# A Mamba-2 mixer: the gate product on VectorE, a shorter norm chain, and 24 unread matmuls ahead of a state update

## The edit

The gate product moves from GpSimd to VectorE, behind the mixing product of the next chunk. The skip product moves to ScalarE, as a scaled copy for each of the eight row groups and each pair of chunks. The Newton rounds go from four to three, in the mixer and in the feed-forward part. One tile moves ahead of TensorE's wait for the variance; the spread matmul writes another bank (`pS`); the product with the norm, the fp16 split and the output projection go by halves; ScalarE's order of gates and splits in the tail changes. In the third chunk TensorE runs 24 matmuls whose result nothing reads, between a tile and the state matmuls.

```diff
+WARM = 24
-NLINK = 13
+NLINK = 10
@@ tensor
+        def warm(s):
+            pe.wait_ge(s_e, 1 + s * 2 * NC + 2 * NC)
+            for k in range(WARM):
+                nc.tensor.matmul(pE[0][:, 0:TH], w["in_h"][:, k % KD, 0:P], xt_h[:, k % KD, 0:TH], start=True, stop=True)
...
-        def rsqrt_rows(s, proj):
-            if proj:
-                pe.wait_ge(s_gc, 1 + (s + 2) * 3)
-            pe.wait_ge(s_ms, 1 + s + 1)
+        def rsqrt_rows(s):
+            pe.wait_ge(s_state, 1 + (s + 1) * 2 * NC)
             pe.wait_ge(s_diag, 1 + s * NT + NT)
-            last = nc.tensor.matmul(pM[:, 0:T], ones[:], diag[:].rearrange("p t n -> p (t n)"), start=True, stop=True)
+            last = nc.tensor.matmul(pS[:, 0:T], ones[:], diag[:].rearrange("p t n -> p (t n)"), start=True, stop=True)
...
         def out_proj(s, t, half):
-            pe.wait_ge(s_yl[t], 1 + s + 1)
-            pe.wait_ge(s_yh, 1 + s * NT + t + 1)
+            pe.wait_ge(s_yl[t], 1 + 2 * s + half + 1)
+            pe.wait_ge(s_yh, 1 + 2 * s * NT + 2 * t + half + 1)
...
                     scan_y(s, c)
                     for k in tiles[0:1]:
                         tile(s + 1, k)
+                    if proj and c == 2:
+                        warm(s)
                     next_state(s, par, c)
...
             square_sums(s, proj)
             if proj:
+                tile(s + 1, IN_TAIL[2])
                 wait_dt_b_g(s + 1)
-                tile(s + 1, IN_TAIL[2])
+                x_pair(s + 1, 1 - par, 0, 0)
                 dt_b_g(s + 1, 1 - par)
-                x_pair(s + 1, 1 - par, 0, 0)
-            rsqrt_rows(s, proj)
+            rsqrt_rows(s)
@@ scalar
+        def skip(s, par, pair):
+            ps = slice(pair * P, (pair + 1) * P)
+            act.wait_ge(s_xp, 1 + s * NC + 2 * pair + 2)
+            for j in range(JT):
+                last = act.activation(xT[par][:, j, ps], xT[par][:, j, ps], ACT.Copy, scale=d_skip[:, j:j + 1])
+            last.then_inc(s_xd, 1)
+
+        def y_hi(s, par, t):
+            for half in range(2):
+                js = slice(half * JT // 2, (half + 1) * JT // 2)
+                act.wait_ge(s_yn, 1 + 2 * s * NT + 2 * t + half + 1)
+                act.activation(y_h[t][:, js, :], xT[par][:, js, t * P:(t + 1) * P], ACT.Copy).then_inc(s_yh, 1)
...
+            y_hi(s, par, 0)
+            if proj:
                 gate_in(s + 1, other, IN_TAIL[3] - NCONV)
-            for t in range(NT):
-                act.wait_ge(s_yn, 1 + s * NT + t + 1)
-                act.activation(y_h[t], xT[par][:, :, t * P:(t + 1) * P], ACT.Copy).then_inc(s_yh, 1)
-                if proj:
-                    gate_in(s + 1, other, JT - 2 + t)
+            y_hi(s, par, 1)
+            if proj:
+                gate_in(s + 1, other, IN_TAIL[4] - NCONV)
+                gate_in(s + 1, other, IN_TAIL[5] - NCONV)
             if proj:
                 decays(s + 1, 0)
+                skip(s + 1, other, 0)
                 decays(s + 1, 1)
...
             if proj:
+                skip(s + 1, other, 1)
                 decays(s + 1, 3)
@@ gpsimd
             for c in range(NC):
-                if c == 0:
-                    skip(s, par, 0)
-                gated(s, par, c)
-                if c + 1 < NC:
-                    skip(s, par, c + 1)
-                if c > 0:
-                    sum_squares(s, c - 1)
-            sum_squares(s, NC - 1)
+                sum_squares(s, c)
...
-            pool.tensor_tensor(y_l[1], xT[par][:, :, P:2 * P], y_h[1], ALU.subtract).then_inc(s_yl[1], 1)
+            for half in range(2):
+                js = slice(half * JT // 2, (half + 1) * JT // 2)
+                pool.wait_ge(s_yh, 1 + 2 * s * NT + 2 + half + 1)
+                pool.tensor_tensor(y_l[1][:, js, :], xT[par][:, js, P:2 * P], y_h[1][:, js, :],
+                                   ALU.subtract).then_inc(s_yl[1], 1)
@@ vector
-            for i in range(4):
+            for i in range(3):
...
+        def gated(s, par, c):
+            cs = slice(c * CHUNK, (c + 1) * CHUNK)
+            dve.wait_ge(s_ya, 1 + s * NC + c + 1)
+            dve.wait_ge(s_free, 1 + (s + 1) * NPROJ)
+            dve.tensor_tensor(xT[par][:, :, cs], xT[par][:, :, cs], gate[par][:, :, cs], ALU.mult).then_inc(s_y, 1)
...
                 if c < NC - 1:
                     mix(s, par, c + 1)
+                gated(s, par, c)
                 if proj and c == 1:
                     dt_parts(s + 1, 1 - par)
...
             dve.wait_ge(s_rb, 1 + s + 1)
-            for t in range(NT):
...
+            y_norm(par, 0)
+            for half in range(2):
+                js = slice(half * JT // 2, (half + 1) * JT // 2)
+                dve.wait_ge(s_yh, 1 + 2 * s * NT + half + 1)
+                dve.tensor_tensor(y_l[0][:, js, :], xT[par][:, js, 0:P], y_h[0][:, js, :],
+                                  ALU.subtract).then_inc(s_yl[0], 1)
+            if proj:
+                x_dt(s + 1, 1 - par, 0, 0)
+            y_norm(par, 1)
...
-NNEWTON = 15
+NNEWTON = 12
```

More of the change, by code:

```diff
@@ L597, in step @@
                 silu(s + 1, other, 0)
-                act.wait_ge(s_yl[0], 1 + s)
-                act.wait_ge(s_yl[1], 1 + s)
+                act.wait_ge(s_yl[0], 1 + 2 * s)
+                act.wait_ge(s_yl[1], 1 + 2 * s)
             for c in range(1, NC):
@@ L689, in scalar @@
         act.wait_ge(s_olo, JT)
+        act.wait_ge(s_rest, 48)
         decays(0, 0, first=True)
+        skip(0, 0, 0)
         decays(0, 1, first=True)
@@ L695, in scalar @@
         decays(0, 2, first=True)
+        skip(0, 0, 1)
         decays(0, 3, first=True)
@@ L699, in gpsimd @@
     def gpsimd(pool, head):
[L700 to L712, removed]
         def normalise(b):
@@ L744, in step @@
                 normalise(s + 2)
-            pool.wait_ge(s_yh, 1 + s * NT + 2)
-            pool.tensor_tensor(y_l[1], xT[par][:, :, P:2 * P], y_h[1], ALU.subtract).then_inc(s_yl[1], 1)
+            for half in range(2):
[3 more added lines that the diff above has]
+                                   ALU.subtract).then_inc(s_yl[1], 1)
         used = [0]
@@ L820, in rsqrt @@
                 ins = dve.scalar_tensor_tensor(rs[:], b, 1.5, rs[:], ALU.add, ALU.mult)
-                if i < 3:
+                if i < 2:
                     link(ins)
@@ L913, in add_skip, with y_norm @@
             dve.wait_ge(s_yp, 1 + s * NC + c + 1)
-            dve.wait_ge(s_xd, 1 + s * NC + c + 1)
+            dve.wait_ge(s_xd, 1 + s * (NC // 2) + c // 2 + 1)
             dve.tensor_tensor(xT[par][:, :, cs], pY[:, :].rearrange("p (j l) -> p j l", j=JT), xT[par][:, :, cs],
                               ALU.add).then_inc(s_ya, 1)
+        def gated(s, par, c):
[3 more added lines that the diff above has]
+            dve.tensor_tensor(xT[par][:, :, cs], xT[par][:, :, cs], gate[par][:, :, cs], ALU.mult).then_inc(s_y, 1)
+        def y_norm(par, t):
+            ts = slice(t * P, (t + 1) * P)
+            for half in range(2):
+                js = slice(half * JT // 2, (half + 1) * JT // 2)
+                dve.tensor_tensor(xT[par][:, js, ts], xT[par][:, js, ts],
+                                  pS[:, None, ts].to_broadcast([P, JT // 2, P]),
+                                  ALU.mult).then_inc(s_yn, 1)
         def x1_tile(s, t):
@@ L960, in step @@
                 dt_b_g(s + 1, 1 - par)
-                x_dt(s + 1, 1 - par, 0, 0)
             else:
@@ L999, in second @@
             mix(s, par, 1)
+            gated(s, par, 0)
         wlinks = [0]
```

## What the kernel has to compute

```
x = u                                            # 2048 x 512, fp32
z, xBC, dt = layernorm(x) @ W_in.T               # 1024 | 1024+64+64 | 16
xBC = silu(causal_conv4(xBC) + conv_b)           # -> x, B, C
dt  = softplus(dt + dt_bias);  A = -exp(A_log)
y   = chunked_scan(x, dt, A, B, C)               # chunks of 64 rows, a 64x64 state per head
y   = y + x * D
y   = y * silu(z)                                # the gate product
y   = y * rsqrt(mean(y*y) + 1e-5) * norm_w       # the norm
x   = x + y @ W_out.T
x   = x + rmsnorm(fp4_swiglu(layernorm(x)))      # the second half of the kernel
```

## The kernel as it stood

| | before |
|---|---|
| time, median of three runs | 924.18 us (923.16 to 927.2) |
| the profiled execution, its span | 927.85 us, 926.1 us |
| TensorE matmul, busy | 750.9 us (81%) |
| VectorE, busy | 695.7 us (75%) |
| ScalarE, busy | 489.8 us (53%) |
| GpSimd, busy | 399.6 us (43%) |
| one mixer step (from one activation of line 555 on the chain, at 303.30 us, to the next, at 370.13 us) | 66.8 us |
| feed-forward part, from about 680 us on | 246 us, clock 0.99 |
| granted clock, mean of the run | 0.915 |

### Its profile

The page is one execution under the profiler, slowest core; times in us unless marked ns, Lnnn a source line. Parts: engine busy times, 40 slices in busy tenths (PEclk is TensorE's granted clock), DMA queues, the critical chain, the costliest instruction groups (busy, mean ns, idle before and its releaser), DMA issues.

```text
span 926.1 us, 14791 instructions
## 1 busy us (share of the span) xinstructions
PE 750.9 (81%) x4955; PEld 438.4 (47%) x4976; DVE 695.7 (75%) x1262; ACT 489.8 (53%) x911; POOL 399.6 (43%) x359
## 2 busy tenths in 40 slices
PE   0357779789689788889789795665679999999997
PEld 0246555565465565566566563321224444444443
DVE  5687697687686885976976978889988767875771
ACT  3664553644544644555546533145566666676651
POOL 6003254253252342442442525236776656566640
PEclk9978888979979989889889989698889999999999
DMA  9024010300300300201101115030000000010012
GB/s 337 34 34 101 3 24 1 93 2 1 95 1 1 93 1 25 71 1 59 35 1 47 25 47 185 0 114 0 0 1 1 1 1 1 1 46 1 1 47 91
DMA packets 16430, 37.59 MB, mean 41 GB/s; under 512 B 3617, under 2 KB 3809, under 8 KB 15329
## 3 DMA queue, kind: packets, MB, share of 16 engines
q1 hardware_dynamic: 16352, 36.59, 13.3%
HBM read 27.41 MB, written 9.18 MB: 40 GB/s over the span
## 4 chain that ended last, share of the span: by engine, by line
PE 59%; DVE 23%; issue 9%; ACT 7%; POOL 1%; DVEq 0%; ACTq 0%; DMA 0%; POOLq 0%
PE pA L327 7%; PE pA L328 7%; PE pA L329 7%; PE f_pQ L1267 7%; PE f_pQ L1268 7%; DVE acc L843 4%; PE f_pD L1280 4%; PE f_pD L1281 4%; PE f_pD L1279 3%; PE pS L406 3%; PE pY L398 2%; PE pE L378 2%; PE pX L387 2%; DVE late L900 1%; DVE late L908 1%
## 5 line engine op out<-in xcount | busy, mean ns | idle before, releaser
L327 PE MATMUL pA<-m_xt_h,early_w_in_h 128*128 128x259 f16 x576 | 172.4, 299 | 50.9 <-DVE early_w_in_l L1021 22.7
L328 PE MATMUL pA<-m_xt_l,early_w_in_h 128*128 128x259 f16 x576 | 170.6, 296 | 0.0
L329 PE MATMUL pA<-m_xt_h,early_w_in_l 128*128 128x259 f16 x576 | 170.1, 295 | 0.0
L1386 POOL TENSOR_TENSOR f_parts_a<-f_parts_a,f_parts_b 128x512 f32<-128x512 f32 x88 | 114.6, 1302 | 115.2 <-DVE f_parts_b L1453 115.2
L843 DVE SCALAR_TENSOR_TENSOR acc<-raw,conv_w,acc 128x256 f32<-128x256 f32 x216 | 114.3, 566 | 15.6 <-ACT raw L540 12.3
L327 PEld LDWEIGHTS pA<-m_xt_h,early_w_in_h 128*128 128x128 f16 x576 | 60.5, 105 | 90.7 <-issue 45.7
L1453 DVE SCALAR_TENSOR_TENSOR f_parts_a<-f_pQ,early_gsc,f_parts_a 128x512 f32<-128x512 f32 x88 | 65.7, 747 | 47.0 <-ACT f_parts_a L1313 40.0
L1313 ACT ACTIVATE f_parts_a<-f_pQ,early_gsc 128x512 f32<-128x512 f32 x88 | 60.4, 686 | 73.4 <-PE f_pQ L1268 72.7
L1267 PE MATMUL f_pQ<-early_w_in_l,early_word 128*128 128x512 f16 x176 | 70.6, 401 | 30.3 <-DVE f_parts_b L1453 14.6
L728 POOL TENSOR_TENSOR late<-late 128x256 f32<-128x256 f32 (+2 forms) x96 | 60.0, 625 | 55.5 <-ACT late L586 49.6
L711 POOL TENSOR_TENSOR early_reused<-early_reused 128x512 f32<-128x512 f32 x16 | 29.8, 1861 | 95.1 <-issue 66.4
(11 more groups left out here) (212 smaller groups left out, 1727.9 us busy)
## 6 DMA issues: line engine op xcount, KB each, us to landing
late<-in_w_in SPq DMA_DIRECT2D x4, 1152.0 KB, 13.8
early_reused<-in_u SPq DMA_DIRECT2D x8, 512.0 KB, 4.8
seg_r<-seg_scratch SPq DMA_DIRECT2D x16, 256.0 KB, 5.2
late<-in_u SPq DMA_DIRECT2D x8, 512.0 KB, 4.1
x_scratch<-late SPq DMA_DIRECT2D x8, 512.0 KB, 2.8
out<-f_o SPq DMA_DIRECT2D x3, 1024.0 KB, 4.3
decay<-in_w_out SPq DMA_DIRECT2D x1, 2048.0 KB, 7.8
early_w_in_h<-x_scratch SPq DMA_DIRECT2D x2, 1024.0 KB, 6.3
```

The source lines that it names most:

```text
L327: nc.tensor.matmul(out, a_h, b_h, start=start, stop=False)
L328: nc.tensor.matmul(out, a_h, b_l, start=False, stop=False)
L329: return nc.tensor.matmul(out, a_l, b_h, start=False, stop=stop)
L1386: pool.tensor_tensor(a, a, part_b[:, gu, G % 2, :], ALU.add).then_inc(s_c, 1)
```

## Measured

The kernel now needs 4.1% less time.

The kernel takes 885.9 us (median of four runs, 885.12 to 888.22) against 923.73 us before: a ratio of 0.9587, 95% interval 0.9557 to 0.9617, which is 38 us. The profiled execution after spans 883.9 us, 42.2 us less than the profiled one of before, whose own time of 927.85 us lay some 4 us above its median.

The account below looks back on a forecast made before the run. Seven mixer steps, about 67 us each, hold the path, alternating between TensorE and VectorE, with no single bound. Gains of 1.1 + 1.5 + 2.0 = 4.6 us a step, 4.3 kept, times seven, 30 us: 894 us, range 876 to 912.

Parts of the forecast that it names:

- The slow VectorE operations are GpSimd's doing: Ahead of the third chunk's decayed product: GpSimd's gate product slows two VectorE operations beside it; moving it removes 1.8 us.
- The way it named to the other side: Slow VectorE operations have another cause; four gates add 2.7 us a step, ScalarE's order 1.8 us: 937 us; slower 0.06.
- the 2.6 us that it set against its costs for the norm stretch: In the 937 us case, the saving a step in the norm stretch, against 2.7 us and 1.8 us of added costs.
- The third chunk's decayed product comes some 1.1 us sooner: On VectorE in each mixer step: 1.8 us of shared cost goes, the gate product adds about 0.7 us.
- That is the whole of the relief: Relief from GpSimd counted over two VectorE operations ahead of the third chunk's decayed product only: 1.1 us a step net.
- The unread matmuls delay nothing and give back 1.5 us a step: 24 matmuls, about 2.6 us, fit TensorE's 4.2 us wait; some 3 us of projection at clock 0.50 shrink by 1.5 us.
- The norm stretch nets 2 us: Around the variance: 1.2 us wait, 0.6 us links and perhaps 2 us of clock saved, against some 1.8 us TensorE wait.
- The wait that it named for these 1.8 us: Before the output projection TensorE waits for the last two gate activations, behind the second normalised half on ScalarE: some 1.8 us.
- The tile ahead of the wait: In the norm stretch a tile now ahead of TensorE's wait on the variance removes that 1.2 us wait.
- ScalarE's skip copies fall into idle time: On ScalarE in each step: the added skip copies, estimated at 5 us, fall into its idle time.
- Of 4.6 us a step, 4.3 are kept: Per mixer step, the gains 1.1 + 1.5 + 2.0 make 4.6 us; 4.3 us is kept for slack lost.

## Review

### Why the prediction was right, and which term was too small

The main cause of the 38 us is that the gate and the skip product left GpSimd, where they stopped VectorE's operations: with only these two put back the kernel takes 911.45 us, 22 us more by the ratios to the kernel before (0.9825 against 0.9587). VectorE then waits for nothing from a step's first convolutions up to the variance, and still the variance starts 2.8 us later: its operations last longer. Next come the one projection tile ahead of the wait for the variance (put back alone, 903.31 us, 15.8 us more) and the unread matmuls (left out alone, 897.12 us, 9.8 us more). The three sum to 47.6 us, more than the 38, so they overlap; how was not separated. One sign of it: with an unread product added on GpSimd, the clock in the norm stretch stood at 0.50 in every second step, where it had been 1.00 in all.

The prediction, 894 us within 876 to 912, held with 885.9 us. Its points:

- *The slow VectorE operations are GpSimd's doing.* Right. An unread product on GpSimd, which nothing waits for, made a VectorE operation of 0.42 us take 1.14 us, and the kernel 25 us slower by the ratios (0.9860 against 0.9587). The way it named to the other side, another cause of those operations and 937 us, is excluded by that run; the 2.6 us that it set against its costs for the norm stretch were not worked out.
- *The third chunk's decayed product comes some 1.1 us sooner.* Right: it came 1.2 us sooner within the step (13.6 to 12.3 us), with the gate product ahead of it.
- *That is the whole of the relief.* This is the term that was mis-sized. It was read off two VectorE operations on dt and not followed to the six convolutions of the next chunk, which took 4.25 us before the change and 2.45 us after it; less some 0.6 us for the gate product now ahead of them, that is the further 1.2 us won from the third chunk's decayed product to the fourth's, for which the forecast had nothing. With gate and skip product put back on GpSimd they take 5.01 us, and the variance starts 2.8 us later (31.8 against 29.0 us), not 1.1 us. Seven steps of the missing 1.2 us are 8 us, which is what the forecast fell short by; its smaller misses cancel (0.4 us too much from there to the variance, 0.3 us withheld for slack).
- *The unread matmuls delay nothing and give back 1.5 us a step.* Right: TensorE's wait behind them is 0.4 us, and without them the step is 1.5 us longer (62.3 against 60.8 us). Without them TensorE idled 3.1 us, and the granted clock went to 0.52 (close to 1.2 GHz) in what followed; with them it stayed at 1.00. The Trainium skill, TensorE: Matmul & The Clock Gate, section "Part 1: The HAM clock gate", has an idle array drop to half rate and activity bring it back; the two traces agree. In one of the six steps without them the clock held after a wait of 2.7 us, and that step took 60.9 us.
- *The norm stretch nets 2 us.* Right in sum, 2.1 us, but by two errors that cancel, which is luck: 3.1 us were won up to the normalised product where the forecast had 3.8 us (1.2 of wait, 0.6 of links, 2 of clock), and 1.0 us was given back up to the next block's exponentials where it had 1.8 us. The wait that it named for these 1.8 us, TensorE's for the last gate activation, is 0.9 us and was 0.6 us before; a new wait of 1.1 us for the products of x and dt was not foreseen. The tile ahead of the wait was seen rightly: put back alone it costs 2.4 us a step (63.2 against 60.8 us), within the 3.2 us that the forecast gave the wait and the clock together.
- *ScalarE's skip copies fall into idle time.* Right: 16 copies take 4.9 us a step, all behind the first exponential, and the time from there to the next step is the same as before (20.9 and 20.8 us).
- *Of 4.6 us a step, 4.3 are kept.* The six steps seen gained 5.5 us each as a mean, so the 0.3 us withheld for slack were not lost.

What the shorter Newton chain alone is worth was not tried; its three links are 0.6 us of a step by the trace.

### What to carry to other kernels

When an operation takes three times as long in one place as its like elsewhere, look what GpSimd runs beside it: a product moved from GpSimd to VectorE can free more of VectorE's time than it takes (VectorE's busy time fell 21.3 us with 22.6 us of products added, and the Newton operations left out are only some 11 us of what went). Sum that relief over every overlap, not at the first one. And count a gap in TensorE's work twice, once as the wait and again as the clock behind it: filling it with unread work, or moving one independent tile into it, was worth 9.8 and 15.8 us of 924 here.

### What the runs showed of the hardware that was not expected

- The stop works both ways and to the end of an instruction: VectorE's operation ended 0.27 to 0.28 us after GpSimd's, whether the GpSimd product took 2.12, 1.04 or 1.15 us, and an operation that had begun before GpSimd's kept its 0.41 us. GpSimd's sums of squares, which stayed there, are no exception: after the change six convolutions took 3.08 us beside one of them and 2.45 us without.
- The clock fell in some steps and not in others of the same run: with an unread GpSimd product, and again with the tile put back, steps with their norm stretch at 0.50 stood beside steps at 1.00, with nearly the same start of the variance (31.4 us from the step's beginning against 31.4 to 32.1 us in the one run, 28.9 to 29.4 us against 28.9 us in the other). What decides it stays open.
- Work that nothing reads cost nothing where TensorE would have waited: of a wait of 3.1 us the 24 matmuls left 0.4 us.
